# An LSTM tower on one core: embedding prologue rebuilt, embedding slots redistributed, cell values moved to PSUM

## The chip, the core and the metric

The kernel runs on one core of a Trainium2 chip. The metric is the device time of one execution in microseconds. Before the change the median of 3 runs is 1823.07 us (1823.03 to 1824.31).

## What is computed

Tokens `x` (16 rows of 512) index an embedding; each token takes the 9 neighbouring rows of the table, and a linear map gives 64 channels (`h`). Then come a bidirectional LSTM encoder over time, a decoder LSTM whose input is constant, and a small mixture of experts, each added to `h`.

```python
def _L0_tok_ref(x, emb, W, b):
    idx = jnp.clip(x[..., None] + offsets, 0, INP_SIZE - 1)
    out = jnp.einsum('btkh,ohk->bto', emb[idx], W) + b
def step(carry, xw):                       # every LSTM, hidden size 128
    z = xw + h @ U                         # gates i, f, g, o
    c = f * c + i * g
    h = o * jnp.tanh(c)
h = _L0_tok_ref(x, emb, W, b)
h = h + attn(_layernorm(h))                # forward and reverse LSTM, last h of both -> decoder LSTM -> Wo
h = h + ffn(_layernorm(h))                 # router, softmax, top 2 of 6 experts
```

## The kernel before

Everything is written out by hand on five engines, ordered by semaphores. Hidden values lie on the 128 partitions, the batch of 16 on the free axis. A matmul operand in f32 is split into a high and a low f16 part, and each product takes three f16 matmuls (`hi*hi`, `lo*hi`, `hi*lo`). The recurrence of one step of one direction is `recur` (12 matmuls: 8 that want `hhi`, then 4 that want `hlo`), then ScalarE's four gates (`act_step`), VectorE's `forget` (L875, f times c), `cell` (L883, a scan that writes the new c), ScalarE's tanh(c) (`act_cell`, L380), and VectorE's `hidden` (L888 writes `hhi` in f16, L890 the same value as `h32`) and `low` (L895, `hlo = h32 - hhi`).

Stages, in order of time. `d` is the direction: `f` forward, `b` reverse.

- **Prologue.** The embedding works in chunks of 128 tokens; chunks are numbered j from -LEAD = -6. For six chunks (L452, L647, L863) each engine walks through eight slots `h` of its `embed`: GpSimd gathers table rows, TensorE transposes them (L592, L589) into `pA` and `pB`, ScalarE and VectorE make the high and low parts (L396 to L402, `low_rows` L816), TensorE does the 15 products into `pB`, VectorE adds the bias (`hx`, L831) and normalises, TensorE transposes the result, ScalarE stores it in `xT`. The weights of the encoder are split in between (L463, L869). `rows` holds two chunks: the next gather into a half starts after its transposes.
- **Encoder, first half** (256 steps): each iteration of `pair` has 8 steps and 2 directions, so 16 half steps k. The two directions alternate: VectorE does `front(k+1)` (`forget`, `low` of the other direction, `cell`, then one slot of the embedding) and then `hidden(k+1)`. Two chunks are embedded meanwhile, 8 slots each: slot h runs in half step k = h (and h + 8). On VectorE: slot 0 `xn` and `hx`, 1 and 2 statistics, 3 `ve` and the low part of `pB` (`e_r4`), 4 `xn32`, 5 to 7 the low parts of `pA` (128, 128, 256 columns). On TensorE: slots 0, 1, 3, 4 one f32 transpose each, 2 two small ones, 5 to 7 five products each. TensorE does slot h right after the recurrence matmuls of half step h, thus before VectorE reaches its own slot h. 28 iterations are a loop; the last embeddings and the rest of the half follow written out.
- **Encoder, second half** (`pair_apart`, 256 steps): no embedding; both directions in each step. VectorE's order is forget f, cell f, forget b, cell b, hidden f, low f, hidden b, low b.
- **Decoder** (`chunk`, 512 steps in 64 chunks of 8): one direction, c in the PSUM bank `z_f_b`; the experts of the chunk before are worked in between. In step 7, ScalarE does two of three `relu2` (L482) ahead of tanh(c), and VectorE's `exs` (L998) waits for GpSimd's `ex` (L349).

In both halves of the encoder c, tanh(c) and `h32` are SBUF tensors (`cs`, `tc`, `h32`); in the decoder c is in PSUM and the other two are in SBUF.

## Time and profile before

| what | value |
|---|---|
| median of 3 runs | 1823.07 us |
| the profiled execution: time, span of its instructions | 1825.34 us, 1823.5 us |
| busy: TensorE, weight load, VectorE, ScalarE, GpSimd | 1555.4, 1297.9, 1446.0, 1111.0, 256.2 us |
| granted TensorE clock, mean | 0.506 of full |
| prologue | up to the first `hhi` at 38.0 us |
| encoder, first half | 38 to 503 us: 256 steps |
| encoder, second half | 503 to 941 us: 256 steps in 438 us |
| decoder | 945 to 1808 us: 512 steps in 863 us |

The stages come from the first and last start of the groups of instructions and from the busy times by stretch. In a timeline row the first number is the start in us, the second the length; `x2` merges neighbours; brackets show idle time of that engine and what ended it. Lengths of neighbours overlap, since engines take the next instruction before the last has written.

### The profile page before, as it was taken

The page shows a single profiled execution, that of the slowest core. Times are in us where ns is not written, and L with a number is a line of the kernel's source. Part 1 is how long each engine was busy: PE and PEld are TensorE (multiplying, and loading weights), DVE is VectorE, ACT ScalarE, POOL GpSimd, SP SyncE. Part 2 cuts the span into 40 slices and gives each one's busy share as a digit, 9 for nine tenths or more (in the row PEclk, how much of TensorE's full clock was granted, in tenths as well). Part 3 has the DMA queues.
Part 4 walks back from the last instruction along what each step waited for, and adds up shares of the span by engine and source line. Part 5 has one row for each costly group of instructions (what it writes and reads, how often), then busy time and mean ns, then how long its engine had stood idle before and what let it go on. Part 6 is the DMA issues. An engine that isn't in the chain of part 4 may idle for free.

```text
span 1823.5 us, 78427 instructions
## 1 busy us (share of the span) xinstructions
PE 1555.4 (85%) x25216; PEld 1297.9 (71%) x25216; DVE 1446.0 (79%) x9964; ACT 1111.0 (61%) x8726; POOL 256.2 (14%) x341
## 2 busy tenths in 40 slices
PE   5999999999877777777768888888888888888887
PEld 4888888888666666666656777777777777777775
DVE  5999999999788888888876777777777777777776
ACT  4777777777677777777754444444545444445443
POOL 3222222222000000000001111111111111111111
PEclk7555555555555555555555555555555555555555
DMA  3111111111000000000000000000000000000000
GB/s 112 40 39 40 45 39 39 41 44 33 3 1 0 0 0 0 0 0 0 0 1 3 2 3 2 2 3 2 2 3 2 3 2 2 3 2 3 2 2 4
DMA packets 17737, 23.81 MB, mean 13 GB/s; under 512 B 12709, under 2 KB 12710, under 8 KB 17702
## 3 DMA queue, kind: packets, MB, share of 16 engines
q0 software_dynamic: 5120, 18.88, 3.7%
q1 hardware_dynamic: 12582, 4.50, 1.0%
q8 instruction: 18, 0.29, 0.1%
q14 instruction: 17, 0.14, 0.0%
HBM read 21.27 MB, written 2.10 MB: 13 GB/s over the span
## 4 chain that ended last, share of the span: by engine, by line
DVE 36%; issue 32%; PE 14%; ACT 9%; POOL 8%; DVEq 1%; DMA 0%; POOLq 0%; ACTq 0%
PE z_igo_f L521 7%; DVE csf L883 6%; POOL ex L349 6%; DVE csb L883 5%; DVE gfcf L875 5%; DVE hhif L888 4%; DVE rT_lo L816 4%; PE z_f_f L521 3%; ACT gff L365 3%; DVE gfcb L875 3%; DVE h32b L890 3%; ACT tcf L380 2%; PE z_igo_b L521 2%; POOL rstd L347 2%; DVE h32f L890 1%
## 5 line engine op out<-in xcount | busy, mean ns | idle before, releaser
L521 PEld LDWEIGHTS z_igo_f<-hhif,hi 128*128 128x128 f16 x3072 | 222.8, 105 | 315.9 <-DVE hhif L888 301.0
L521 PE MATMUL z_igo_f<-hhif,hi 128*128 128x16 f16 x3072 | 311.5, 182 | 144.1 <-DVE hhif L888 136.1
L365 ACT ACTIVATE gff<-z_f_f 128x16 f32<-128x16 f32 x1024 | 186.3, 182 | 373.1 <-PE z_f_f L521 369.3
L521 PE MATMUL z_igo_f<-hhif,lo 128*128 128x16 f16 x3072 | 288.4, 175 | 0.0
L521 PE MATMUL z_igo_f<-hlof,hi 128*128 128x16 f16 x3072 | 233.9, 175 | 0.0
L521 PEld LDWEIGHTS z_igo_f<-hhif,lo 128*128 128x128 f16 x3072 | 231.2, 109 | 0.0
L888 DVE SCALAR_TENSOR_TENSOR hhif<-gof,tcf 128x16 f16<-128x16 f32 x1024 | 176.9, 173 | 57.6 <-ACT tcf L380 25.9
L875 DVE TENSOR_TENSOR gfcf<-gff,z_f_b 128x16 f32<-128x16 f32 x512 | 87.5, 171 | 144.4 <-ACT gff L365 136.2
L895 DVE TENSOR_TENSOR hlof<-h32f,hhif 128x16 f16<-128x16 f32 x1024 | 179.4, 175 | 26.2
L376 ACT ACTIVATE gof<-z_igo_f 128x16 f32<-128x16 f32 x1024 | 196.6, 192 | 0.0
L521 PE MATMUL z_f_f<-hlof,hi 128*128 128x16 f16 x1024 | 195.9, 191 | 0.0
L367 ACT ACTIVATE gif<-z_igo_f 128x16 f32<-128x16 f32 x1024 | 188.6, 184 | 0.0
L368 ACT ACTIVATE gfcf<-z_igo_f 128x16 f32<-128x16 f32 x1024 | 185.1, 181 | 0.0
L521 PE MATMUL z_f_f<-hhif,hi 128*128 128x16 f16 x1024 | 178.6, 174 | 0.0
L521 PE MATMUL z_f_f<-hhif,lo 128*128 128x16 f16 x1024 | 178.5, 174 | 0.0
L890 DVE SCALAR_TENSOR_TENSOR h32f<-gof,tcf 128x16 f32<-128x16 f32 x1024 | 172.8, 169 | 0.0
L521 PEld LDWEIGHTS z_igo_f<-hlof,hi 128*128 128x128 f16 x3072 | 171.9, 108 | 0.0
L380 ACT ACTIVATE tcf<-z_f_b 128x16 f32<-128x16 f32 x512 | 95.6, 187 | 122.5 <-DVE z_f_b L883 122.5
L349 POOL TENSOR_TENSOR ex<-ebase,dl 128x8 f32<-128x8 f32 x64 | 105.4, 1647 | 446.6 <-DVE dl L995 446.6
L521 PE MATMUL z_igo_b<-hhib,hi 128*128 128x16 f16 x1536 | 151.5, 179 | 2.9 <-DVE hhib L888 0.2
L380 ACT ACTIVATE tcb<-csb 128x16 f32<-128x16 f32 x512 | 111.1, 217 | 68.9 <-DVE csb L883 38.9
L521 PE MATMUL pB<-fxT,w 128*128 128x128 f32 x512 | 149.2, 448 | 4.1 <-ACT fxT L501 0.4
(210 smaller groups left out, 6201.0 us busy)
## 6 DMA issues: line engine op xcount, KB each, us to landing
out_h<-yout SPq DMA_DIRECT2D x64, 32.0 KB
rows<-in_table,idx_c POOLq DMA_INDIRECT x62, 3.6
raw<-in_L_attn_Wd SPq DMA_DIRECT2D x2, 256.0 KB, 5.4
raw<-in_L_attn_Uf SPq DMA_DIRECT2D x1, 256.0 KB, 2.9
raw<-in_L_attn_Ub SPq DMA_DIRECT2D x1, 256.0 KB, 4.2
raw<-in_L_attn_Wf SPq DMA_DIRECT2D x2, 128.0 KB, 5.4
raw<-in_L_attn_Wb SPq DMA_DIRECT2D x2, 128.0 KB, 5.5
raw<-in_L_attn_Ud SPq DMA_DIRECT2D x1, 256.0 KB, 5.4
```

The lines of the kernel that those rows point to most:

```text
L349: nc.gpsimd.tensor_tensor(ex[:], ebase[:], dl[:], ALU.pow).then_inc(f_ex, 1)
L365: a.activation(gf[d][:], z_f[d][:, k * B:(k + 1) * B], ACT.Sigmoid, scale=1 / S).then_inc(af_, 1)
L367: a.activation(gi[d][:, :, 1], z[:, 0:B], ACT.Sigmoid, scale=1 / S)
L368: a.activation(gfc[d][:, :, 0], z[:, B:2 * B], ACT.Tanh, scale=1 / S).then_inc(ai_, 1)
L376: nc.scalar.activation(go[d][:], z[:, 2 * B:3 * B], ACT.Sigmoid, scale=1 / S).then_inc(ao_, 1)
L380: nc.scalar.activation(tc[d][:], c_[:, :, 1], ACT.Tanh).then_inc(at_, 1)
L521: return nc.tensor.matmul(o, l, r, start=start, stop=True, skip_group_check=True)
L875: v.tensor_tensor(gfc[d][:, :, 1], gf[d][:], c_[:, :, 1], ALU.mult).then_inc(dp_, 1)
L883: v.tensor_tensor_scan(c_.rearrange("p b k -> p (b k)"), gi[d][:].rearrange("p b k -> p (b k)"), gfc[d][:].rearrange("p b k -> p (b k)"), ...
L888: v.scalar_tensor_tensor(out=hhi[d][:, s, :], in0=go[d][:], scalar=HS, in1=tc[d][:], op0=ALU.mult, op1=ALU.mult).then_inc(dhi_, 1)
L890: v.scalar_tensor_tensor(out=h32[d][:], in0=go[d][:], scalar=HS, in1=tc[d][:], op0=ALU.mult, op1=ALU.mult).then_inc(dh_, 1)
L895: v.tensor_tensor(hlo[d][:, s, :], h32[d][:], hhi[d][:, s, :], ALU.subtract).then_inc(dlo_, 1)
```

## The change

- **Prologue.** Six buffers of `rows` are gathered ahead with no wait for transposes; `lead(j)` replaces the slots. It transposes into other banks (`lead_t`, `lead_t4`), alternating by chunk, splits all 512 columns at once, orders the steps by engine, and spreads the four weight splits over four rounds. The load of `Ud` and what follows on SyncE's queue waits for the sixth gather.
- **Spreading.** In the first half the embedding's slots hold other work. VectorE: low parts of `pA` in slots 2, 3, 6, 7 (128 columns each), that of `pB` in slot 5. TensorE: `pA` transposes in 0, 1, 4, 5, products 8 in slot 6 and 7 in slot 7; slot 4 waits for VectorE's slot 3 (`e_lo`), slot 6 for VectorE's slot 5 (`e_r4`). ScalarE: the first `rT_hi` of `pA` in slot 2.
- **Loop body.** VectorE's loop in the first half ends one half step later (after `front(i + STEPS, 1)`).
- **PSUM.** tanh(c) and `h32` go to PSUM in the decoder; c, tanh(c) and `h32` go to `pA` (forward) and `pB` (reverse) in the second half of the encoder, after two copies of c.
- **Decoder.** `y1` moves ahead of `hidden` in step 0, `pr` behind it; of the `relu2` in step 7 one stays ahead of tanh(c).

```diff
-        c_dec = z_f[1][:, 0:2 * B].rearrange("p (b k) -> p b k", k=2)
+        def cell_bank(x):
+
+            return (x[:, 0:2 * B].rearrange("p (b k) -> p b k", k=2), x[:, 2 * B:3 * B], x[:, 3 * B:4 * B])
+
+        own = [(cs[d][:], tc[d][:], h32[d][:]) for d in range(2)]
+        late = [cell_bank(pA), cell_bank(pB)]
+        decode = [cell_bank(z_f[1])]
         b_rows = (z_igo[0][1], z_igo[1][1], z_f[1])
+        lead_t = (pA, z_f[0])
+        lead_t4 = (z_igo[0][0], z_igo[1][0])
+        lead_x = z_igo[1][1]
+        lead_row = (2, 3, 4, 5, 0, 1)
...
+            sp.wait_ge(s_rows[lead_row[LEAD - 1]], 16)
             sp.dma_start(raw[:, UD, :], ud).then_inc(s_dec, 16)
...
+            def gather(k):
+
+                chunk = k // 2 if k % 2 == 0 else NCH - 1 - k // 2
+                nc.gpsimd.indirect_dma_start(rows[:, lead_row[k], :], None, table,
+                                             bass.IndirectOffsetOnAxis(ap=idx[:, chunk:chunk + 1], axis=0)).then_inc(s_rows[lead_row[k]], 16)
+
...
+            gather(4)
+            gather(5)
+            pool.wait_ge(s_const, 7)
...
-        def act_cell(d, c_, at_, dc_, n):
+        def act_cell(d, home, at_, dc_, n):
+            c_, t_, _ = home[d]
             nc.scalar.wait_ge(dc_, n)
-            nc.scalar.activation(tc[d][:], c_[:, :, 1], ACT.Tanh).then_inc(at_, 1)
+            nc.scalar.activation(t_, c_[:, :, 1], ACT.Tanh).then_inc(at_, 1)
...
                 if t:
+                    if h == 2:
+                        act.wait_ge(e_t01, c + SEED)
+                        act.wait_ge(e_conv, c + SEED * 5)
+                        nc.scalar.activation(rT_hi[:, q, 0:2 * P], pA[:, 0:2 * P], ACT.Copy, scale=SX).then_inc(e_hi, SEED // 2)
                     if h == 3:
                         act.wait_ge(e_t4, c + SEED * 7)
-                        if not isinstance(c, int) or c > -SEED * (LEAD - 1):
-                            act.wait_ge(e_conv, c + SEED * 5)
                         nc.scalar.activation(rT_hi[0:D, q, 4 * P:5 * P], pB[0:D, 0:P], ACT.Copy, scale=SX).then_inc(e_hi4, SEED)
-                    if h == 5:
+                    if h == 6:
                         act.wait_ge(e_tr, c + SEED * 7)
-                        nc.scalar.activation(rT_hi[:, q, 0:2 * P], pA[:, 0:2 * P], ACT.Copy, scale=SX).then_inc(e_hi, SEED // 2)
-                    if h == 6:
-                        act.wait_ge(e_lo, c + SEED * 6 + SEED // 2)
...
+            def lead_high(j):
+
+                act.wait_ge(e_xn32, SEED * (j + 5))
+                nc.scalar.activation(xn[:, 0:D], xn32[:], ACT.Copy).then_inc(e_xnhi, SEED)
+
+            def lead(j):
+
+                q = j % 2
+                act.wait_ge(e_t4, SEED * (j + 7))
+                if j > 1 - LEAD:
+                    act.wait_ge(e_conv, SEED * (j + 5))
+                nc.scalar.activation(rT_hi[0:D, q, 4 * P:5 * P], lead_t4[q][0:D, 0:P], ACT.Copy, scale=SX).then_inc(e_hi4, SEED)
+                act.wait_ge(e_tr, SEED * (j + 7))
+                nc.scalar.activation(rT_hi[:, q, 0:4 * P], lead_t[q][:], ACT.Copy, scale=SX).then_inc(e_hi, SEED)
+                if j == -LEAD:
                     act.wait_ge(s_row, 1)
                     act.wait_ge(s_clear, 1)
                     for k in range(3):
                         nc.scalar.activation(bpart[0:PARTS, k * 4 * P:(k + 1) * 4 * P], b_rows[k][0:PARTS, :], ACT.Copy).then_inc(s_bpart, 1)
...
+                if 1 - LEAD <= j <= 4 - LEAD:
+                    k = (UF, UB, WF, WB)[j + LEAD - 1]
+                    act.wait_ge(s_lstm, 16 * 6)
+                    nc.scalar.activation(hi[:, k, :], raw[:, k, :], ACT.Copy, scale=S / HS if k in (UF, UB) else S).then_inc(s_whi, 1)
+                if j >= -3:
+                    lead_high(j - 1)
+                if j >= -4:
+                    col = ((NCH - 3) * D - j // 2 * D) if q else j // 2 * D + 2 * D
+                    act.wait_ge(e_hx, SEED * (j + 5))
+                    nc.scalar.activation(h1[:].rearrange("p c d -> p (c d)")[:, col:col + D], hx[:], ACT.Copy).then_inc(e_h1, SEED)
+                if j >= -3:
+                    col = j // 2 * P + 3 * P if q else (NCH - 1) * P - j // 2 * P
+                    act.wait_ge(e_xnT, SEED * (j + 4))
+                    nc.scalar.activation(xT[:, col:col + P], lead_x[:, 0:P // 2].bitcast(F16), ACT.Copy).then_inc(e_xT, SEED)
+
...
                         relu2(i - 1, 0)
-                        relu2(i - 1, 1)
                     if steps:
-                        act_cell(0, c_dec, dat, ddc, i * STEPS + s + 1)
+                        act_cell(0, decode, dat, ddc, i * STEPS + s + 1)
...
                         if s == 7:
+                            relu2(i - 1, 1)
...
-                if t and h < 5:
+                if t and h in (0, 1, 2, 4, 5):
                     if h == 0:
-                        pe.wait_ge(s_rows[q], i * 16 + 64)
-                        if later or j > -LEAD:
-                            pe.wait_ge(e_split, SEED * (j + 6))
+                        pe.wait_ge(s_rows[q], i * 16 + 32)
+                        pe.wait_ge(e_split, SEED * (j + 6))
+                    if h == 4:
+                        pe.wait_ge(e_lo, SEED * (j + 1))
                     if h == 2:
                         nc.tensor.transpose(pB[0:D, 0:P], rows[:, q, (NK - 1) * P:GK], ident[:]).then_inc(e_t4, SEED)
                     else:
-                        m = h if h < 2 else h - 1
+                        m = h if h < 2 else h - 2
                         tr = nc.tensor.transpose(pA[:, m * P:(m + 1) * P], rows[:, q, m * P:(m + 1) * P], ident[:])
-                        if h == 4:
+                        if h == 1:
+                            tr.then_inc(e_t01, SEED)
+                        if h == 5:
                             tr.then_inc(e_tr, SEED)
-                if c and h >= 5:
-                    if h == 5:
+                if c and h >= 6:
+                    if h == 6:
                         pe.wait_ge(e_split, SEED * (j + 6))
                         if t:
                             pe.wait_ge(e_r4, SEED * (j + 7))
                         if x:
                             pe.wait_ge(e_xT, SEED * (j + 4))
-                    for m, k in PRODUCTS[(h - 5) * 5:(h - 4) * 5]:
+                    for m, k in PRODUCTS[(h - 6) * 8:(h - 5) * 8]:
...
+            def lead(j):
+
+                q = j % 2
+                buf = lead_row[j + LEAD]
+                pe.wait_ge(s_rows[buf], 16)
+                if j >= 2 - LEAD:
+                    pe.wait_ge(e_split, SEED * (j + 5))
+                nc.tensor.transpose(lead_t4[q][0:D, 0:P], rows[:, buf, (NK - 1) * P:GK], ident[:]).then_inc(e_t4, SEED)
+                for m in range(NK - 1):
+                    tr = nc.tensor.transpose(lead_t[q][:, m * P:(m + 1) * P], rows[:, buf, m * P:(m + 1) * P], ident[:])
+                tr.then_inc(e_tr, SEED)
+                if j >= 1 - LEAD:
+                    pe.wait_ge(e_split, SEED * (j + 6))
+                    if j >= -4:
+                        pe.wait_ge(e_hx, SEED * (j + 5))
+                    products(1 - q, e_conv, pB[:, 2 * P:2 * P + D])
+                if j >= -3:
+                    pe.wait_ge(e_xn, SEED * (j + 4))
+                    if j > -3:
+                        pe.wait_ge(e_xT, SEED * (j + 3))
+                    nc.tensor.transpose(lead_x[:, 0:P // 2].bitcast(F16), xn[:], ident16[:]).then_inc(e_xnT, SEED)
...
+            pe.wait_ge(e_split, SEED * LEAD)
+            pe.wait_ge(e_xT, SEED * 2)
             for d in range(2):
                 for g in range(4 if d == 0 else 3):
                     seed_input(d, g, 0, P if d == 0 else NCH * P + SEED * B)
+            pe.wait_ge(e_xT, SEED * 3)
...
+                if h == 2 and t:
+                    dve.wait_ge(e_hi, c + SEED + SEED // 2)
+                    low_rows(q, slice(0, P), pA[:, 0:P], P, e_lo0, SEED)
                 if h == 3:
                     if n:
                         if not steps:
                             dve.wait_ge(e_mv, c)
                         v.tensor_scalar(ve[:], mv[:, 1:2], EPS, None, ALU.add).then_inc(e_ve, SEED)
                     if t:
-                        dve.wait_ge(e_hi4, c + 2 * SEED)
-                        low_rows(q, slice(4 * P, 5 * P), pB[0:D, 0:P], D, e_r4, SEED)
+                        low_rows(q, slice(P, 2 * P), pA[:, P:2 * P], P, e_lo, SEED)
                 if h == 4 and n:
                     dve.wait_ge(e_rstd, c)
                     v.tensor_scalar(xn32[:], hx[:], mv[:, 0:1], rstd[:], ALU.subtract, ALU.mult).then_inc(e_xn32, SEED)
                 if t:
                     if h == 5:
-                        dve.wait_ge(e_hi, c + SEED + SEED // 2)
-                        low_rows(q, slice(0, P), pA[:, 0:P], P, e_lo, SEED // 2)
+                        dve.wait_ge(e_hi4, c + 2 * SEED)
+                        if x:
+                            dve.wait_ge(e_xT, c - SEED)
+                        low_rows(q, slice(4 * P, 5 * P), pB[0:D, 0:P], D, e_r4, SEED)
                     if h == 6:
                         dve.wait_ge(e_hi, c + 2 * SEED)
-                        low_rows(q, slice(P, 2 * P), pA[:, P:2 * P], P, e_lo, SEED // 2)
+                        low_rows(q, slice(2 * P, 3 * P), pA[:, 2 * P:3 * P], P, e_lo0, SEED)
                     if h == 7:
-                        low_rows(q, slice(2 * P, 4 * P), pA[:, 2 * P:4 * P], P, e_split, SEED)
+                        low_rows(q, slice(3 * P, 4 * P), pA[:, 3 * P:4 * P], P, e_split, SEED)
...
+                if j >= -4:
+                    dve.wait_ge(e_hx, SEED * (j + 5))
+                    v.bn_stats(st[:], hx[:]).then_inc(e_st, SEED)
+                dve.wait_ge(e_hi, SEED * (j + 7))
+                low_rows(q, slice(0, 4 * P), lead_t[q][:], P, e_split, SEED)
+                if j >= -4:
+                    dve.wait_ge(e_st, SEED * (j + 5))
+                    v.bn_aggr(mv[:], st[:]).then_inc(e_mv, SEED)
+                if j >= -3:
+                    dve.wait_ge(e_xnhi, SEED * (j + 4))
+                    v.tensor_tensor(xn[:, D:2 * D], xn32[:], xn[:, 0:D], ALU.subtract).then_inc(e_xn, SEED)
+                if j >= -4:
+                    dve.wait_ge(e_mv, SEED * (j + 5))
+                    v.tensor_scalar(ve[:], mv[:, 1:2], EPS, None, ALU.add).then_inc(e_ve, SEED)
+                if j >= 2 - LEAD:
+                    k = (UF, UB, WF, WB)[j + LEAD - 2]
+                    dve.wait_ge(s_whi, j + LEAD - 1)
                     prep(v.scalar_tensor_tensor(out=lo[:, k, :], in0=raw[:, k, :], scalar=S / HS if k in (UF, UB) else S, in1=hi[:, k, :],
                                                 op0=ALU.mult, op1=ALU.subtract), False)
+                if j >= -4:
+                    dve.wait_ge(e_rstd, SEED * (j + 5))
+                    v.tensor_scalar(xn32[:], hx[:], mv[:, 0:1], rstd[:], ALU.subtract, ALU.mult).then_inc(e_xn32, SEED)
...
-            def hidden(d, s, at_, dhi_, dh_, n):
+            def hidden(d, s, home, at_, dhi_, dh_, n):
+                _, t_, h_ = home[d]
                 dve.wait_ge(at_, n)
-                v.scalar_tensor_tensor(out=hhi[d][:, s, :], in0=go[d][:], scalar=HS, in1=tc[d][:],
+                v.scalar_tensor_tensor(out=hhi[d][:, s, :], in0=go[d][:], scalar=HS, in1=t_,
                                        op0=ALU.mult, op1=ALU.mult).then_inc(dhi_, 1)
-                v.scalar_tensor_tensor(out=h32[d][:], in0=go[d][:], scalar=HS, in1=tc[d][:],
+                v.scalar_tensor_tensor(out=h_, in0=go[d][:], scalar=HS, in1=t_,
                                        op0=ALU.mult, op1=ALU.mult).then_inc(dh_, 1)
 
-            def low(d, s, dh_, dlo_, n):
+            def low(d, s, home, dh_, dlo_, n):
                 dve.wait_ge(dh_, n)
-                v.tensor_tensor(hlo[d][:, s, :], h32[d][:], hhi[d][:, s, :], ALU.subtract).then_inc(dlo_, 1)
+                v.tensor_tensor(hlo[d][:, s, :], home[d][2], hhi[d][:, s, :], ALU.subtract).then_inc(dlo_, 1)
...
+            def hide(i, k):
+
+                s, d = divmod(k, 2)
+                hidden(d, s, own, at[d], dhi[d], dh[d], i + s + 1)
+
             def pair(i, now, after):
 
-                for k in range(2 * STEPS):
-                    s, d = divmod(k, 2)
-                    hidden(d, s, at[d], dhi[d], dh[d], i + s + 1)
+                for k in range(1, 2 * STEPS):
+                    hide(i, k)
                     if k < 2 * STEPS - 1:
                         front(i, k + 1, *now)
-                    elif after:
-                        front(i + STEPS, 0, *after)
+                if after:
+                    front(i + STEPS, 0, *after)
+                    hide(i + STEPS, 0)
+                    front(i + STEPS, 1, *after)
...
+            dve.wait_ge(e_xT, SEED * NCH)
+            for d in range(2):
+                dve.wait_ge(dc[d], T // 2)
+                v.tensor_copy(late[d][0], own[d][0]).then_inc(s_late, 1)
+            dve.wait_ge(s_late, 2)
...
                     if first:
+                        if s == 0:
+                            dve.wait_ge(f_proj, i)
+                            if second:
+                                dve.wait_ge(f_yres, i - 1)
+                            v.scalar_tensor_tensor(out=y1[:], in0=pA[:, 0:D], scalar=1 / S,
+                                                   in1=h1[:, bass.ds(a, 1), :].rearrange("p c d -> p (c d)"),
+                                                   op0=ALU.mult, op1=ALU.add).then_inc(f_y1, 1)
...
+                        hidden(0, s, decode, dat, ddhi, ddh, n)
+                        low(0, s, decode, ddh, ddlo, n)
+
+                    if second and s == 0:
+                        route(i - 1, 4)
+                        v.tensor_scalar(pr[:], ex[:], exr[:], None, ALU.mult).then_inc(f_route[3], 1)
+                    if first and s == 0:
+                        dve.wait_ge(f_y1, i)
+                        v.bn_stats(st[:], y1[:]).then_inc(f_st, 1)
...
```

## Rows read from the trace of the kernel before

**Rows 1.** The timeline, prologue, TensorE: start us, length us, engine, line, operation.

```profile
7.87 0.66 PE L592 MATMUL pA<-ident,rows 128*128 128x128 f32 x2 [7.87 <-DMA rows<-in_table,idx]
...
35.45 0.23 PE L521 MATMUL z_igo_f<-ones,bpart 128*128 128x64 bf16 x1 [1.31 <-DVE lo L869]
```

**Rows 2.** The timeline, VectorE, one half step of the encoder's first half.

```profile
389.58 0.22 DVE L883 TENSOR_TENSOR_SCAN csb<-gib,gfcb 128x32 f32<-128x32 f32 x1
...
389.79 0.28 DVE L816 SCALAR_TENSOR_TENSOR rT_lo<-pB,rT_hi 64x128 f16<-64x128 f32 x1
390.08 0.17 DVE L888 SCALAR_TENSOR_TENSOR hhib<-gob,tcb 128x16 f16<-128x16 f32 x1
...
390.47 0.22 DVE L883 TENSOR_TENSOR_SCAN csf<-gif,gfcf 128x32 f32<-128x32 f32 x1
```

**Rows 3.** The timeline, TensorE around slot 7 of an embedding, first half.

```profile
392.39 0.19 PE L521 MATMUL z_f_b<-hlob,hi 128*128 128x16 f16 x1
...
392.65 0.24 PE L521 MATMUL pB<-cw_lo,rT_hi 128*128 128x64 f16 x1
392.70 0.24 PE L521 MATMUL pB<-cw_hi,rT_lo 128*128 128x64 f16 x1
...
393.14 0.20 PE L521 MATMUL z_igo_f<-hhif,hi 128*128 128x16 f16 x1
...
393.38 0.17 PE L521 MATMUL z_f_f<-hlof,hi 128*128 128x16 f16 x1
...
393.82 0.45 PE L592 MATMUL pA<-ident,rows 128*128 128x128 f32 x1
```

**Rows 4.** The timeline, VectorE in the same stretch.

```profile
392.16 0.17 DVE L895 TENSOR_TENSOR hlob<-h32b,hhib 128x16 f16<-128x16 f32 x1
...
393.05 0.17 DVE L895 TENSOR_TENSOR hlof<-h32f,hhif 128x16 f16<-128x16 f32 x1
...
393.28 0.40 DVE L816 SCALAR_TENSOR_TENSOR rT_lo<-pA,rT_hi 128x256 f16<-128x256 f32 x1
```

**Rows 5.** The timeline, VectorE over the end of the first half's loop body.

```profile
401.23 0.23 DVE L883 TENSOR_TENSOR_SCAN csf<-gif,gfcf 128x32 f32<-128x32 f32 x1
...
401.49 0.22 DVE L831 SCALAR_TENSOR_TENSOR hx<-pB,convb 128x64 f32<-128x64 f32 x1
401.95 0.18 DVE L888 SCALAR_TENSOR_TENSOR hhif<-gof,tcf 128x16 f16<-128x16 f32 x1 [0.25 <-ACT tcf L380]
```

**Rows 6.** The timeline, VectorE, one step of the encoder's second half.

```profile
938.92 0.16 DVE L888 SCALAR_TENSOR_TENSOR hhif<-gof,tcf 128x16 f16<-128x16 f32 x1
...
940.49 0.23 DVE L883 TENSOR_TENSOR_SCAN csb<-gib,gfcb 128x32 f32<-128x32 f32 x1
940.63 0.17 DVE L888 SCALAR_TENSOR_TENSOR hhif<-gof,tcf 128x16 f16<-128x16 f32 x1
```

**Rows 7.** Instructions of one line: duration ns minimum/median/maximum, first and last start.

```profile
L883 DVE TENSOR_TENSOR_SCAN csf<-gif,gfcf x512: 216/225/226, 37.5 to 940.1; 128x32 f32<-128x32 f32 x171
...
L883 DVE TENSOR_TENSOR_SCAN z_f_b<-gif,gfcf x512: 231/232/234, 945.2 to 1806.6; 128x32 f32<-128x32 f32 x171
```

**Rows 8.** The same view for tanh(c) and for the forget product.

```profile
L380 ACT ACTIVATE tcf<-csf x512: 215/216/218, 37.7 to 940.4; 128x16 f32<-128x16 f32 x171
...
L380 ACT ACTIVATE tcf<-z_f_b x512: 183/183/215, 945.5 to 1807.0; 128x16 f32<-128x16 f32 x171
...
L875 DVE TENSOR_TENSOR gfcb<-gfb,csb x512: 149/172/178, 38.1 to 940.3; 128x16 f32<-128x16 f32 x171
L875 DVE TENSOR_TENSOR gfcf<-gff,z_f_b x512: 153/172/173, 945.0 to 1806.4; 128x16 f32<-128x16 f32 x171
```

**Rows 9.** The timeline, decoder, steps 6 and 7 of a chunk, GpSimd and VectorE.

```profile
1387.20 1.65 POOL L349 TENSOR_TENSOR ex<-ebase,dl 128x8 f32<-128x8 f32 x1 [7.01 <-DVE dl L995]
...
1388.89 0.16 DVE L998 TENSOR_REDUCE exs<-ex 128x1 f32<-128x8 f32 x1
1389.06 0.18 DVE L888 SCALAR_TENSOR_TENSOR hhif<-gof,tcf 128x16 f16<-128x16 f32 x1
```

122 lines of the change are left out of this document (59 added, 63 removed).

## The prediction

> **What bounds the kernel now.** I read the stage times first (the table above), then in each stage the timeline, since busy shares say little here: no engine is full, and the chain of waits spreads over VectorE, TensorE, ScalarE and GpSimd. Each stage is a small cycle that repeats some 256 or 512 times, so 10 ns on its longest loop are 2.6 or 5 us and 10 ns beside it are nothing. The question for each edit is on which loop it lies.
>
> *First half of the encoder.* A half step takes 0.89 us (scan 389.58 to scan 390.47, [rows 2]). The loop is scan, tanh on ScalarE, `hhi` 0.50 after the scan, `h32`, forget and scan of the other direction 0.39 after `hhi`. It stays in SBUF. Beside it runs TensorE's path: `hhi`, `hlo`, matmul, gate. It has about 0.1 us to spare: behind slot 6 the matmul on `hlo` starts 0.23 after `hlo` (392.16 to 392.39), behind slot 7 it takes 0.33 (393.05 to 393.38), so it is 0.10 late, and the stage keeps its beat all the same [rows 3, 4]. I take 0.105 for the whole margin: the gate that follows ends 0.18 + 0.03 later, about when VectorE reaches the forget product. Sixteen half steps are 14.24 us, an iteration takes 14.55 (407 us for 28): the 0.31 above is VectorE's slot 0, which has two operations (about 0.08, once), and the loop's branch: scan 401.23 to `hhi` 401.95 is 0.72 instead of 0.50 [rows 5].
>
> *Second half.* A step takes 1.71 (938.92 to 940.63, [rows 6]). Two loops are about equal. One goes through tanh(c) of the forward direction. The other is VectorE's own order: `hhi` f, `h32` f, `hlo` f, `hhi` b, `h32` b, `hlo` b, then TensorE, the gate b, forget b and scan b (938.92 to 940.49 in all), and `hhi` f again 0.14 behind scan b, which is VectorE's distance from a scan to an independent operation [rows 6]. This second loop holds no tanh.
>
> *Decoder.* 863/512 = 1.685 a step. In steps 2 and 3 TensorE holds the recurrence back a little (the transpose of `fx`, then two f32 products), and in step 7 GpSimd does.
>
> **The change part by part.** The sum is made against the profiled execution (1825.3 us, span 1823.5), and the difference is then put on the median, 1823.1.
>
> *Prologue: -9.0 us.* From the first transposes at 7.87 to the first seeds at 35.45 there are six rounds of 4.6 us [rows 1]. In the new order a round is bound by one ring: TensorE's transposes (five, 1.3 us by the pitch behind 7.87), ScalarE's high part of 512 columns (0.6, from 0.4 for 256), VectorE's low part (0.65), statistics and `xn` (0.45), and TensorE's small transpose, behind which the next transposes queue (0.4): 3.4 us for the last three. The first three are shorter (2.7), as they have no normalising. 7.9 + 3 x 2.7 + 3 x 3.4 + 0.3 gives 26.5 for the seeds instead of 35.45. The gathers are hidden: they are issued about 1.3 us apart, and the last lands about when its round begins. The wait put before `Ud` on SyncE's queue delays all loads behind it by some 8 us; nothing wants them before the end of the first half, 450 us later. Range -7 to -11.
>
> *Loop body on VectorE: -3.2 us.* The branch now follows slot 1. From `hx` to `hhi` over the branch is 0.46 [rows 5]; slot 1's operation starts 0.14 behind the scan, so `hhi` comes at 0.60 instead of 0.50. The excess is 0.10 instead of 0.22: -0.12 x 27.
>
> *Spreading on VectorE and ScalarE: 0, -0.5 at best.* Each slot has at most 0.28 us of low parts, which fits before `hhi` as slot 3 does today (389.79 + 0.28 against 390.08, [rows 2]); slot 2 waits for ScalarE's 256 columns, as slots 5 and 6 do now.
>
> *Spreading on TensorE: +20 us.* This is the term that speaks against the change. First, slot 7 has seven products instead of five: 2 x 0.053 [rows 3] on top of the 0.10 that already fill the margin. Second, slot 6 waits for `e_r4`, which VectorE now makes in its slot 5. TensorE reaches a slot 0.40 behind the scan before it: slot 7 begins at 392.65, and the scan of half step 6 is 0.14 + 0.89 before 393.28, at 392.25 [rows 3, 4]. VectorE starts `low_rows` 0.21 to 0.28 behind that scan (0.21 is the row at 389.79) and needs 0.28; TensorE starts 0.14 behind the end, by 393.28 + 0.40 against 393.82 [rows 3, 4]. So slot 6 begins at about 0.64, eight products take 0.43, the 8 matmuls on `hhi` 0.24: the matmul on `hlo` starts at 1.31 instead of 1.03 (`hhi` 0.50, `hlo` 0.30 later, 0.23), 0.28 late, of which 0.17 show in scan 7. Queued behind the waiting product on TensorE are just these recurrence matmuls. TensorE goes on late: 0.26 from this matmul to slot 7 (392.39 to 392.65), 0.60 for seven products (0.49 for five, 392.65 to 393.14), 0.24 (393.14 to 393.38) [rows 3], so the matmul for half step 8 starts at 2.41 instead of 1.92, 0.49 late, less 0.105: 0.37. By slot 0 (one f32 transpose, 0.24) it has caught up. 2 chunks x 29 iterations = 58 times 0.35 = +20.3 us. Bounds: if only the two extra products count, 0.09 x 58 = +5; with everything at the late end, +25.
>
> *Two copies of c at the half: +0.5*, about two VectorE operations and their waits, once.
>
> *Second half: +5.1 us.* No row shows ScalarE writing to PSUM. But tanh(c) is not on VectorE's own loop, so what it gains ends at `hhi` f, which stands behind scan b. What counts is VectorE writing `h32` to PSUM, twice in the loop. The scan shows it: 216 to 226 ns into SBUF, 231 to 234 into PSUM [rows 7]; I take 10 ns. Reading c in PSUM costs nothing: the forget product takes 172 ns either way [rows 8]. 2 x 0.010 x 256 = +5.1. Range 0 (a short write is no dearer) to +7.
>
> *Decoder: -11.6 us.* tanh(c) reads PSUM 33 ns faster than SBUF (183 against 216, [rows 8]). For the write I take the same 33 as the nearest row; the bounds are 0 and a third more, 45. `h32` costs +10 ns. Of the eight steps of a chunk the gain of tanh counts in four (0, 1, 4, 5); in steps 2 and 3 TensorE sets the pace and in 6 and 7 GpSimd does (below), while the 10 ns count in five: 50 - 4 x 33 = -82 ns. In step 7 two `relu2` hold tanh back, and with one of them gone tanh would be in time; but `exs` waits for `ex` from GpSimd (1387.20 + 1.65), starts at 1388.89 and stands ahead of `hhi` on VectorE, which follows 0.08 later at best: 1388.97 instead of 1389.06, -0.09 [rows 9]. Moving `pr` and `y1` takes some 0.01 from the step after. -0.19 x 61 = -11.6. With nothing gained from the write it would be -3.3, with 45 ns -14.
>
> Sum: -9.0 - 3.2 - 0.3 + 20.3 + 0.5 + 5.1 - 11.6 = +1.8 us. 1823.1 + 1.8 = **1825**.
>
> The forget product reads c from SBUF and from PSUM in the same 172 ns [rows 8]. The Trainium skill, "Perfetto Trace Analysis", section "Optimizing Scalar/DVE Operations", gives VectorE about 60 ns of access on SBUF and 125 on PSUM, and ScalarE 93 and 51. By that rule the sum's term for the second half would be several times larger; the trace disagrees on VectorE's reads and agrees on ScalarE's (33 ns where the page has 42).
>
> **The rivals.** *R1, TensorE's margin is larger than I read, or `e_r4` comes before TensorE needs it:* the first half then keeps its beat but for the extra products, +5 instead of +20: 1810. For it: slots 3 of TensorE are empty now and TensorE's transpose at 393.82, 0.14 late as well, costs little [rows 3]; against it: TensorE can't run ahead, every half step it waits for `hhi`. Chance 0.27.
>
> *R2, writing short operands to PSUM costs VectorE nothing:* second half 0, decoder 3 us better: 1817. For it the forget product's equal times, against it the scan's 7 to 12 ns. Chance 0.13.
>
> *R3, the other side: ScalarE's write to PSUM gains nothing.* Place: tanh(c) to `hhi` in the decoder, where tanh is on the loop in half of the steps. Price: 82 + 50 ns x 61 = 8 us: 1833. It decides from a gain below 15 ns a write, where the decoder's steps stop getting shorter. For it: no row shows the write; against it: the read is 33 ns faster. Chance 0.14.
>
> *R4, VectorE's accesses to PSUM are dear in both operands and results:* three accesses more in each loop of the second half at the scan's 12 ns, and as much in the decoder: 256 x 0.036 + 512 x 0.024, 21 us instead of 8: 1838. The equal 172 ns speak against it. The Trainium skill's page named above would have it so, at a higher price. Chance 0.06.
>
> **How the numbers follow.** The forecast's own case has 0.40 and by its bounds runs from 1819 to 1831. The range over the cases leaves out the ends of R1 and R4: 1806 to 1837. The measurement can tell 0.2% (3.6 us). Faster: R1, R2 and 0.06 of the forecast's case, 0.46. Slower: R3, R4 and 0.15, 0.35. Same: 0.19.
>
> **What would show it.** Right: first seeds near 26.5 us; an iteration of the first half near 15.1 us with the `hlo` matmuls behind slots 6 and 7 0.3 and 0.5 us late; `hlo` to `hlo` of the second half 10 ns longer each and a step of 1.73; decoder tanh near 150 ns and steps 0 and 1 near 1.64, step 6 to 7 near 1.70. Wrong: an iteration below 14.5 us (the margin), a second half below 438 us (the write is free, or the loop without tanh isn't the longest), tanh at 183 ns.

## The result, and the profile after

The median is 1808.14 us (1807.85 to 1808.96, 4 runs) beside 1823.21 us before: a ratio of 0.9917, 95% interval 0.9905 to 0.9929, so 15.1 us or 0.8% faster. The forecast was 1825, practically no change. The profiled execution took 1808.19 us with a span of 1806.3; that of before had a span of 1823.5 and lay 2.1 us above its median, so the spans differ by 17.2. The stages below are differences between starts of `hhi` in VectorE's timeline and share out 16.7 of those 17.2; the other 0.5 lies behind the decoder's last `hhi`.

| stage | before | after | difference | forecast |
|---|---|---|---|---|
| prologue, to the first `hhi` | 37.96 | 28.85 | -9.1 | -9.0 |
| first half, with the seam behind it | 465.0 | 473.4 | +8.4 | +17.3 |
| second half | 437.7 | 433.5 | -4.2 | +5.1 |
| decoder | 861.5 | 849.7 | -11.8 | -11.6 |

Two stages came as forecast and two did not. TensorE's granted clock is 0.506 on average in both traces, and by stretch it is alike too: 1.00 (2.4 GHz) up to 20 us and 0.50 (1.2 GHz) from 22 us on. For some executions of the kernel before that were not kept as a trace the record gives 1.0 for the whole, at the same times (1825.2 to 1825.5 us beside 1825.6 and 1825.8 on one chip), so a different clock is not what separates the kernels.

The prologue first, in TensorE's timeline (columns as in [rows 1]). The seeds begin at 26.33 instead of 35.45; the forecast had 26.5. The first `hhi`, 28.85 here, lies between 28.3 and 29.6 in the twelve traces below, all with this same prologue, so the -9.1 is good to about 1 us.

```profile
8.65 0.39 PE L713 MATMUL z_igo_f<-ident,rows 128*64 128x128 f32 x1 [8.65 <-DMA rows<-in_table,idx]
...
26.33 0.24 PE L570 MATMUL z_igo_f<-ones,bpart 128*128 128x64 bf16 x1 [0.44 <-DVE lo L978]
```

The new kernel's first half, TensorE's timeline in slots 6 and 7 of a chunk (it answers to [rows 3]):

```profile
374.04 0.23 PE L570 MATMUL pB<-cw_hi,rT_hi 128*128 128x64 f16 x1
...
374.70 0.17 PE L570 MATMUL z_f_b<-hlob,hi 128*128 128x16 f16 x1
...
374.94 0.24 PE L570 MATMUL pB<-cw_hi,rT_lo 128*128 128x64 f16 x1
...
375.78 0.17 PE L570 MATMUL z_f_f<-hlof,hi 128*128 128x16 f16 x1
```

VectorE's timeline in the same stretch ([rows 4]):

```profile
373.45 0.22 DVE L1000 TENSOR_TENSOR_SCAN csb<-gib,gfcb 128x32 f32<-128x32 f32 x1
373.70 0.28 DVE L899 SCALAR_TENSOR_TENSOR rT_lo<-pB,rT_hi 64x128 f16<-64x128 f32 x1
...
374.25 0.22 DVE L1013 TENSOR_TENSOR hlob<-h32b,hhib 128x16 f16<-128x16 f32 x1
374.39 0.21 DVE L1000 TENSOR_TENSOR_SCAN csf<-gif,gfcf 128x32 f32<-128x32 f32 x1
...
375.22 0.17 DVE L1013 TENSOR_TENSOR hlof<-h32f,hhif 128x16 f16<-128x16 f32 x1
375.35 0.23 DVE L1000 TENSOR_TENSOR_SCAN csb<-gib,gfcb 128x32 f32<-128x32 f32 x1
...
376.43 0.22 DVE L1000 TENSOR_TENSOR_SCAN csf<-gif,gfcf 128x32 f32<-128x32 f32 x1
```

The stall that was forecast is there. Slot 6's products begin 0.06 behind VectorE's `e_r4` part (373.98 to 374.04), the `hlo` matmuls come 0.45 and 0.56 us behind `hlo` instead of 0.23, and the scans 0.94, 0.96 and 1.08 apart instead of 0.89.

The loop's end of the first half in VectorE's timeline ([rows 5]): the branch is no longer in front of `hhi` f, which follows the scan by 0.51 (383.80 to 384.31).

```profile
383.80 0.23 DVE L1000 TENSOR_TENSOR_SCAN csf<-gif,gfcf 128x32 f32<-128x32 f32 x1
383.95 0.20 DVE L909 TENSOR_TENSOR xn<-xn 128x64 f16<-128x64 f32 x1
384.06 0.22 DVE L914 SCALAR_TENSOR_TENSOR hx<-pB,convb 128x64 f32<-128x64 f32 x1
384.31 0.18 DVE L1006 SCALAR_TENSOR_TENSOR hhif<-gof,tcf 128x16 f16<-128x16 f32 x1
```

One step of the second half in VectorE's timeline ([rows 6]) takes 1.70 instead of 1.71 (with the loop's last step the means are 1.700 and 1.716).

```profile
918.77 0.16 DVE L1006 SCALAR_TENSOR_TENSOR hhif<-gof,pA 128x16 f16<-128x16 f32 x1
918.83 0.18 DVE L1008 SCALAR_TENSOR_TENSOR pA<-gof,pA 128x16 f32<-128x16 f32 x1
919.05 0.17 DVE L1013 TENSOR_TENSOR hlof<-pA,hhif 128x16 f16<-128x16 f32 x1
...
920.33 0.23 DVE L1000 TENSOR_TENSOR_SCAN pB<-gib,gfcb 128x32 f32<-128x32 f32 x1
920.47 0.16 DVE L1006 SCALAR_TENSOR_TENSOR hhif<-gof,pA 128x16 f16<-128x16 f32 x1
```

Instructions of three lines of the new kernel, durations minimum/median/maximum (before: [rows 7, 8]): tanh(c) fell from 216 and 183 to 168 ns, the scan of the second half rose from 225 to some 232, and `h32` into PSUM takes 172 to 179 instead of 168.

```profile
L407 ACT ACTIVATE z_f_b<-z_f_b x512: 168/168/168, 940.6 to 1790.2; 128x16 f32<-128x16 f32 x171
...
L407 ACT ACTIVATE pA<-pA x256: 168/168/168, 502.1 to 935.5; 128x16 f32<-128x16 f32 x128
...
L1000 DVE TENSOR_TENSOR_SCAN pA<-gif,gfcf x256: 231/233/233, 501.8 to 935.2; 128x32 f32<-128x32 f32 x128
...
L1008 DVE SCALAR_TENSOR_TENSOR pA<-gof,pA x256: 170/179/180, 502.4 to 935.8; 128x16 f32<-128x16 f32 x128
L1008 DVE SCALAR_TENSOR_TENSOR pB<-gob,pB x256: 171/172/173, 502.7 to 936.2; 128x16 f32<-128x16 f32 x128
```

The decoder's chunk fell from 13.490 to 13.304 us. In step 7 ([rows 9]), by VectorE's timeline of the new kernel, `exs` still stands ahead of `hhi`, 0.08 before it, as forecast:

```profile
1258.29 0.16 DVE L1136 TENSOR_REDUCE exs<-ex 128x1 f32<-128x8 f32 x1
1258.37 0.16 DVE L1006 SCALAR_TENSOR_TENSOR hhif<-gof,z_f_b 128x16 f16<-128x16 f32 x1
```

### The profile page after: what moved, and what is told of

Read it like the earlier page. It is cut to its first block, busy times and chain, and to the rows that moved or that the text cites. A ratio compares the mean times of both kernels' runs of the same rounds, so it can differ in the third digit from the quotient of the medians.

```text
span 1806.3 us, 78360 instructions
## 1 busy us (share of the span) xinstructions
PE 1549.5 (86%) x25216; PEld 1291.5 (72%) x25216; DVE 1444.7 (80%) x10012; ACT 1093.4 (61%) x8720; POOL 257.4 (14%) x337
## 4 chain that ended last, share of the span: by engine, by line
issue 30%; PE 29%; DVE 26%; POOL 8%; ACT 6%; DVEq 0%; DMA 0%; POOLq 0%; ACTq 0%
PE z_igo_f L570 11%; POOL ex L375 6%; PE z_f_f L570 5%; PE z_igo_b L570 5%; DVE gfcf L991 4%; ACT gff L391 4%; PE pB L570 4%; DVE pB L1000 3%; DVE pA L1000 3%; DVE hhif L1006 3%; PE pA L642 2%; POOL rstd L373 2%; DVE gfcb L991 2%; DVE csf L1000 1%; DVE csb L1000 1%
## 5 line engine op out<-in xcount | busy, mean ns | idle before, releaser
L407 ACT ACTIVATE z_f_b<-z_f_b 128x16 f32<-128x16 f32 x512 | 86.0, 168 | 123.9 <-DVE z_f_b L1000 122.8
L570 PE MATMUL z_igo_b<-hhib,lo 128*128 128x16 f16 x1536 | 144.0, 174 | 0.0
L373 POOL TENSOR_TENSOR rstd<-ve,halfneg 128x1 f32<-128x1 f32 x64 | 35.0, 547 | 746.1 <-DVE ve L1175 746.1
L1000 DVE TENSOR_TENSOR_SCAN z_f_b<-gif,gfcf 128x32 f32<-128x32 f32 x512 | 118.7, 232 | 17.5
L570 PEld LDWEIGHTS z_igo_b<-hhib,hi 128*128 128x128 f16 x1536 | 119.5, 106 | 14.6 <-DVE hhib L1006 11.8
```

What stands on the lines that cost most here:

```text
L373: nc.gpsimd.tensor_tensor(rstd[:], ve[:], halfneg[:], ALU.pow).then_inc(f_rstd, 1)
L407: nc.scalar.activation(t_, c_[:, :, 1], ACT.Tanh).then_inc(at_, 1)
L570: return nc.tensor.matmul(o, l, r, start=start, stop=True, skip_group_check=True)
L1000: v.tensor_tensor_scan(c_.rearrange("p b k -> p (b k)"), gi[d][:].rearrange("p b k -> p (b k)"), gfc[d][:].rearrange("p b k -> p (b k)"), ...
```

## The experiments

The stages follow one another and hardly touch, so one kernel can carry an edit in each. All start from the new kernel; e3, e7, e8, e9, e11 and e12 have e1's old spreading besides. Half step k is the distance from the `hhi` of k to that of k + 1, in a loop of the first half. *Iteration* is one of the first half's loop (16 half steps), *step* one of the second half without its loop's last, *last* the last one of eight, *chunk* one of the decoder; all are means of `hhi`'s distances. Ratios are to the kernel before, on the same chip; "one run" stands where a kernel was executed once. Kernels with the same first half agree within 0.006 us an iteration, except e8, which is 0.03 below e1 and e12 for no reason that the runs show.

| kernel | first half | iteration | second half | step | last | decoder | chunk | ratio (95%) |
|---|---|---|---|---|---|---|---|---|
| before | 465.0 | 14.545 | 437.7 | 1.711 | 1.753 | 861.5 | 13.490 | 1 |
| new | 473.4 | 14.809 | 433.5 | 1.699 | 1.705 | 849.7 | 13.304 | 0.9917 (0.9905-0.9929) |
| e1_old_spread | 461.3 | 14.385 | 436.6 | 1.699 | 1.807 | 849.4 | 13.300 | 0.9858 (0.9842-0.9874) |
| e2b_r4_early | 465.7 | 14.528 | 433.5 | 1.700 | 1.705 | 849.7 | 13.304 | 0.9876 (0.9859-0.9892) |
| e3_eight_seven | 466.4 | 14.550 | 436.3 | 1.697 | 1.810 | 850.4 | 13.315 | one run |
| e4_c_only | 473.9 | 14.806 | 434.0 | 1.701 | 1.707 | 854.9 | 13.385 | 0.9939 (0.9922-0.9955) |
| e5_c_tanh | 473.9 | 14.811 | 428.8 | 1.681 | 1.686 | 847.3 | 13.267 | one run |
| e6_own_h32 | 473.4 | 14.812 | 440.8 | 1.710 | 1.862 | 856.2 | 13.406 | one run |
| e7_xn_pad | 464.7 | 14.483 | 433.7 | 1.700 | 1.706 | 849.4 | 13.300 | 0.9870 (0.9853-0.9886) |
| e8_best | 460.8 | 14.354 | 428.8 | 1.681 | 1.686 | 847.5 | 13.270 | 0.9811 (0.9797-0.9824) |
| e9_unrotated | 465.9 | 14.572 | 436.7 | 1.699 | 1.809 | 849.5 | 13.302 | one run |
| e10_pad3 | 474.2 | 14.811 | 433.6 | 1.699 | 1.709 | 849.6 | 13.304 | one run |
| e11_five_seven_three | 461.9 | 14.386 | 429.0 | 1.682 | 1.686 | 847.4 | 13.268 | 0.9809 (0.9796-0.9823) |
| e12_tanh_only | 461.6 | 14.381 | 429.3 | 1.683 | 1.687 | 847.6 | 13.273 | one run |

**What the spreading costs.** The embedding's slots are put back as in the kernel before, on all engines (waits and counts likewise); for TensorE:

```diff
-                if t and h in (0, 1, 2, 4, 5):
+                if t and h < 5:
...
-                if c and h >= 6:
+                if c and h >= 5:
...
-                    for m, k in PRODUCTS[(h - 6) * 8:(h - 5) * 8]:
+                    for m, k in PRODUCTS[(h - 5) * 5:(h - 4) * 5]:
```

> Spreading undone (slots of the embedding as in the kernel before), new prologue, rotated loop body and PSUM homes kept. Theory A: the spreading cost much (the excess of half steps 5 to 7 and 13 to 15, 0.59 us an iteration) and the rotated loop body gained more than the 3.2 us forecast, since its branch is hidden wholly: an iteration of the first half goes from 14.81 to 14.3 us, the first half from 473.4 to about 458, the median from 1808 to about 1793. Rival B: the loop body gained the 3.2 us of the forecast and no more: an iteration of 14.42, the first half about 462, the median about 1797. Rival C: the spreading costs nothing and the 8 us longer first half come from the rotated body: 473, 1808.

An iteration of 14.385 and 12.1 us off the stage: the spreading costs that much. It lies between theories A and B, nearer to B. The second half became 3 us longer, though nothing in it was changed, which no theory had (below, the loop's place); it is part of why the median is 1799.5 (before on this chip: 1825.4).

**Products or wait.** First the wait alone. VectorE's slots 4 and 5 change places, and ScalarE's copy to `xT` goes to slot 5, behind `e_r4`:

```diff
-                if h == 4 and n:
+                if h == 5 and n:
                     dve.wait_ge(e_rstd, c)
...
-                    if h == 5:
+                    if h == 4:
                         dve.wait_ge(e_hi4, c + 2 * SEED)
-                        if x:
-                            dve.wait_ge(e_xT, c - SEED)
                         low_rows(q, slice(4 * P, 5 * P), pB[0:D, 0:P], D, e_r4, SEED)
...
-                if x and h == 4:
+                if x and h == 5:
```

> New kernel with the low part of the fifth block (e_r4) in VectorE's slot 4 and xn32 in slot 5; ScalarE's copy to xT goes to its slot 5, behind e_r4. TensorE's slot 6 has then not to wait for e_r4; the eight and seven products stay. Theory W (of the 0.42 us by which an iteration of 14.81 is longer than with the old spreading, 0.165 are the products and the other 0.26 the wait): an iteration of 14.55, the first half 7.5 us shorter, the median 7 us shorter. Rival X (the 0.26 come from the transposes in slots 4 and 5 or from VectorE's own slots): an iteration stays above 14.7.

Then the old spreading with the new division of the products (`PRODUCTS[(h - 6) * 8:(h - 5) * 8]` in slots 6 and 7):

> Spreading undone, but with the fifteen products in slots 6 and 7 (eight and seven) instead of five in each of slots 5, 6 and 7. Theory W: an iteration is at most 0.1 us longer than with the whole spreading undone. Rival P: 0.3 us longer or more.

An iteration of 14.528 against 14.809, and of 14.550 against 14.385: the wait carries 0.28 us, the products 0.165. Theory W holds in the first run; in the second the result is nearer to it than to P, though above its 0.1. A first form of the first edit left ScalarE's copy where it was and gave no result, since ScalarE and VectorE would then have read one PSUM bank with nothing to order them. For it W had been put at 14.4 or less and P above 14.65; the 14.528 lies between. In e2b's timeline slot 6 starts with the engine's beat, 0.40 behind the scan at 367.21 instead of 0.59:

```profile
367.61 0.24 PE L572 MATMUL pB<-cw_hi,rT_hi 128*128 128x64 f16 x1
...
368.28 0.19 PE L572 MATMUL z_f_b<-hlob,hi 128*128 128x16 f16 x1
...
369.38 0.17 PE L572 MATMUL z_f_f<-hlof,hi 128*128 128x16 f16 x1
```

By half steps, the products' run (e3) shows where the margin lies: eight products in slot 6 cost nothing (half step 6 at 0.888), seven in slot 7 make half step 7 1.027 instead of 0.904.

**Rotation of the loop body.** The old spreading with `pair` as in the kernel before:

```diff
-                for k in range(1, 2 * STEPS):
+                for k in range(2 * STEPS):
                     hide(i, k)
...
-                if after:
-                    front(i + STEPS, 0, *after)
-                    hide(i + STEPS, 0)
-                    front(i + STEPS, 1, *after)
+                    elif after:
+                        front(i + STEPS, 0, *after)
```

> Old spreading and VectorE's loop body of the first half as before (the back edge behind slot 0 of the next chunk, not behind slot 1). Theory B (the rotation gains 0.16 us an iteration, 4.5 us in all, not the 3.2 forecast): 14.545 us an iteration, the first half 465 to 466. Rival (the rotation gains nothing; the 0.16 come from ScalarE's or GpSimd's side of the change): 14.385 as with the rotated body.

14.572, and the stage 4.6 us longer than with the rotated body (465.9 to 461.3). The half step with the branch falls from 1.125 to 0.905, and 0.04 comes up in the first of the next iteration (0.888 to 0.932). Whether that 0.04 is the branch's isn't shown, since half step 8, where no branch lies, has 0.935 too. The loop also begins at another instruction of VectorE's program in this run, 110 instead of 117. In the kernel before it begins at 125, and its branch half step is 1.123 there, so the place doesn't explain the gain.

**The homes of c, tanh(c) and `h32`.** c alone in PSUM, in both later stages:

```diff
-        late = [cell_bank(pA), cell_bank(pB)]
-        decode = [cell_bank(z_f[1])]
+        late = [(cell_bank(pA)[0], tc[0][:], h32[0][:]), (cell_bank(pB)[0], tc[1][:], h32[1][:])]
+        decode = [(cell_bank(z_f[1])[0], tc[0][:], h32[0][:])]
```

> New kernel with c alone in PSUM in the second half and in the decoder; tanh(c) and h32 in SBUF. Theory I (VectorE issues the next operation sooner when an operand is read from PSUM, and so gains in the second half): a step of the second half is 1.715 again, as before, the stage 437.5 us; decoder tanh 183 ns again and a chunk 13.40 us (before 13.49, less the 0.09 of relu2), so the decoder is 6 us longer than the new one and the median about 1818. Rival: the gain of the second half is that of c alone: a step stays at 1.70, the median about 1814.

Theory I fell: the step stays at 1.70, and the median is the rival's 1814. The decoder's chunk is 13.385, so moving `relu2`, `y1` and `pr` is worth 0.105 (0.095 in the step with `relu2`, 0.011 behind it; forecast 0.09 and 0.01), and tanh(c) and `h32` the other 0.081. Next with tanh(c) in PSUM too, `h32` in SBUF (`cell_bank(pA)[1]` and so on in the same lines):

> New kernel with c and tanh(c) in PSUM, h32 in SBUF, in the second half and in the decoder. Theory F (h32's write to PSUM is free for the loop, tanh's write gains 15 ns): second half 433.5 to 434 us, decoder chunk 13.30 us, as in the new kernel. Rival (h32's PSUM write costs 10 ns in five steps of a chunk): a chunk of 13.25, and the second half 5 us shorter.

Here theory F fell, and the rival is right: without `h32` in PSUM a step is 1.681 (new kernel 1.700) and the second half 4.7 us shorter; a chunk is 0.037 shorter, 2.4 us in all (the rival had 0.05). Then everything in SBUF in the second half, and c and `h32` in PSUM in the decoder (`late = own`; the two copies are gone):

> New kernel with c, tanh(c) and h32 in SBUF in the second half (the two copies at the half gone), and with tanh(c) in SBUF, c and h32 in PSUM in the decoder. Theory T (in the second half the loop through tanh(c) of the forward direction was the longer of the two by 12 ns, and reading c from PSUM takes 32 ns off it, so that VectorE's own loop is left): a step of 1.712 in place of 1.700, tanh 216 ns, the stage 437 us. Rival (c's home is nothing; the gain came from where the code lies): 433.5. Decoder: a chunk of 13.385, as with c alone, if h32's write is free; 13.43 if it costs 10 ns.

Tanh takes 216 ns again and a step 1.710, 0.009 above c alone, as theory T has it. The trace shows its place too, though not at `hhi` f, which stands 0.14 behind scan b in all of these kernels. From the end of tanh f to `h32` f there are 125 ns (median) in the kernel before and in e6, and 125 is also what the decoder shows in the steps in which `hhi` has to wait for tanh (kernel before, tanh(c) in SBUF). With c alone in PSUM (e4) it is 138: `h32` f no longer waits. The stage, 440.8, is longer than its 437 by the last step of the loop (1.862; 1.753 in the kernel before with the same instructions, see the loop's place below). The decoder's 13.406 is between both expectations: 0.02 for `h32`, where new kernel and e5 gave 0.037. Last, in the second half tanh(c) alone in PSUM, on the kernel with the old spreading and the loop at 707 (e8 below):

```diff
+        late_bank = [cell_bank(pA), cell_bank(pB)]
+        late = [(cs[d][:], late_bank[d][1], h32[d][:]) for d in range(2)]
```

> As the kernel with the old spreading, h32 in SBUF and the loop at 707, but in the second half tanh(c) alone in PSUM: c stays in SBUF. Two terms are told apart that were only seen together. Theory V: VectorE issues hhi, h32 and hlo 5 ns sooner each when tanh(c) is read from PSUM, whatever c's home (hhi to h32 of the backward direction 0.080 instead of 0.086), and ScalarE's tanh, which reads c in SBUF and writes PSUM, takes 216 - 15 = 201 ns; the loop through tanh(c) is then the longer one again, 1.712 - 0.015 = 1.697 less what h32 and hlo give back on the way, so a step between 1.685 and 1.697 us. Rival: VectorE gains only where c is in PSUM too: a step of 1.71.

1.683: theory V, and a little more than it promised (1.685 to 1.697), since the write alone takes tanh to 187 ns, not 201. With a tanh as long as in e4 (184 ns) a step is 0.018 shorter than there, so this gain isn't tanh's length but lies on VectorE. From e4 to e5 the distances `hhi` to `h32` and `h32` to `hlo` fall from 67 and 202 to 62 and 198 ns on the forward side and from 85 and 203 to 80 and 198 on the reverse side (medians), 19 ns together; in e12 they are 63, 198, 81 and 197. Tanh by its line, first with c alone in PSUM (e4):

```profile
L407 ACT ACTIVATE tcf<-pA x256: 184/184/185, 502.0 to 935.9; 128x16 f32<-128x16 f32 x128
```

In this kernel (e12), tanh, and VectorE's `h32`, 164 ns where it was 168:

```profile
L408 ACT ACTIVATE pA<-csf x256: 187/187/189, 490.7 to 919.9; 128x16 f32<-128x16 f32 x128
...
L1003 DVE SCALAR_TENSOR_TENSOR h32f<-gof,pA x256: 163/164/165, 491.0 to 920.2; 128x16 f32<-128x16 f32 x128
```

VectorE's timeline of a step with c and tanh(c) in PSUM (e5) shows where the 18 ns of `h32` lie: `h32` f to `hlo` f is 0.20 here and 0.22 in the new kernel (918.83 to 919.05), and likewise shorter on the other side.

```profile
915.99 0.16 DVE L1006 SCALAR_TENSOR_TENSOR hhif<-gof,pA 128x16 f16<-128x16 f32 x1
916.05 0.17 DVE L1008 SCALAR_TENSOR_TENSOR h32f<-gof,pA 128x16 f32<-128x16 f32 x1
916.25 0.17 DVE L1013 TENSOR_TENSOR hlof<-h32f,hhif 128x16 f16<-128x16 f32 x1
...
917.67 0.16 DVE L1006 SCALAR_TENSOR_TENSOR hhif<-gof,pA 128x16 f16<-128x16 f32 x1
```

**Where the loop lies.** The last step of the second half's loop was 1.81 with the old spreading, with the same instructions in the loop. Only their place on VectorE had moved, from instruction 707 of its program to 702. To bring the loop back to 707, nine waits already met were put ahead of the loop (and `xn` was moved to slot 1 in the first half):

```diff
-            dve.wait_ge(s_late, 2)
+            for _ in range(10):
+                dve.wait_ge(s_late, 2)
```

> Old spreading (first half at 14.385 us an iteration), with two more edits. First, VectorE's subtraction to xn goes from slot 0 to slot 1 of a chunk: if the excess of half steps 0, 8 and 9 (45 ns each) is that of two operations in slot 0, an iteration is 14.25 to 14.3, 3 us less over the stage; if slot 1 then pays the same, nothing changes. Second, nine waits that are already met stand ahead of VectorE's loop of the second half, so that the loop begins at the same instruction number as in the new kernel (707 instead of 702). Theory L (the last step of that loop takes 1.81 instead of 1.705 us since the branch's fetch depends on where the loop lies): 1.705 again, the second half 433.4 instead of 436.6. Rival: 1.81 as before. With both: a median about 6 us below that with the old spreading alone.

Theory L holds: 1.706, and 433.7 for the stage. The other edit cost 0.10 an iteration (14.483), as the half steps 8 and 9 stay at 0.93 and 0.94 and half step 0, where the branch lies, rises to 1.01. So the median didn't fall by 6 us as expected: the ratio is 0.9870 beside e1's 0.9858. Then five such waits on the new kernel, which put its loop at 710:

> New kernel with waits that are already met ahead of VectorE's loop of the second half, so that the loop begins at instruction 710 instead of 707 and nothing else changes. Theory L (the branch's price goes by where the loop lies: 707 and 714 were cheap, 702 and 704 were 0.10 us dearer): the last step of the loop goes from 1.705 to 1.81 or stays, by whether 710 is like 702 in steps of eight; the gap in VectorE's branch instructions is 0.29 us where it is dear and 0.19 where it is cheap, and nothing else in the stage moves.

1.709: cheap. So places 702 (three kernels) and 704 (e6) were dear, 706 (e2b), 707, 710 and 714 (the kernel before) cheap. That this goes in steps of eight is ruled out by 702 and 710; the rule itself stays open. VectorE's timeline shows it in the last step between `hlo` b and the forget product, 0.47 us in e1:

```profile
914.30 0.17 DVE L1007 TENSOR_TENSOR hlob<-pB,hhib 128x16 f16<-128x16 f32 x1
914.77 0.17 DVE L985 TENSOR_TENSOR gfcf<-gff,pA 128x16 f32<-128x16 f32 x1 [0.30 <-ACT gff L391]
```

And 0.37 us in the new kernel:

```profile
922.82 0.17 DVE L1013 TENSOR_TENSOR hlob<-pB,hhib 128x16 f16<-128x16 f32 x1
923.19 0.17 DVE L991 TENSOR_TENSOR gfcf<-gff,pA 128x16 f32<-128x16 f32 x1 [0.19 <-ACT gff L391]
```

**All that gained, together.** Old spreading, c and tanh(c) in PSUM, `h32` in SBUF, the loop at 707:

> Old spreading, c and tanh(c) in PSUM but h32 in SBUF (second half and decoder), and nine met waits ahead of VectorE's loop of the second half so that it begins at instruction 707. If the terms measured apart add up: first half 461, second half 429, decoder 847 us, a median some 18 to 20 us below that of the new kernel (ratio to the kernel before 0.981). Rival: the terms hide one another, and it is no better than the old spreading alone (ratio 0.986).

The terms add up: a ratio of 0.9811, 1789.24 us, 19 us below the new kernel and 34 below the one before. A further division of the products, `PRODUCTS[(0, 5, 12)[h - 5]:(5, 12, 15)[h - 5]]`:

> As the kernel with the old spreading, h32 in SBUF and the loop at 707, but with five, seven and three products in slots 5, 6 and 7 instead of five each. Eight products in slot 6 cost nothing (half step 6 at 0.888 us) while seven in slot 7 made half step 7 0.12 longer; so with three in slot 7 half step 7 should be at 0.89 (from 0.905), and e_conv comes 0.1 us sooner, so that half step 8 should be at 0.89 instead of 0.935: an iteration of 14.385 falls by 0.1 or somewhat more, 3 us in all. Rival: slot 6's two more products are paid in half step 6 or 7, and nothing is gained.

Half step 7 fell to 0.887, but half steps 8 and 0 are 0.950, where they were 0.935 and 0.93 in e1, and half step 9 stays at 0.935. A ratio of 0.9809 is no difference: the rival's total, though half steps 6 and 7, where it put the price, don't pay it. So the last products were not what held slot 0 up; what does is open.

## Why the prediction was wrong

The sum of the terms, +1.8 us, was 17 us off the medians' difference and 19 off that of the spans; the range, 1806 to 1837, just reached the result. Two steps failed: the first half came out 8.9 us below its forecast, most of it TensorE's term for the spreading, and the second half 9.3 below, since tanh(c) was held to be off the longest loop. In the first half the runs chain up: 465.0 before, 465.9 with the copies, the old spreading and the old loop body (e9), 461.3 with the loop body (e1), 473.4 with the spreading. Step by step:

- **Prologue**, -9.0: measured -9.1, in part by luck. The first transposes came at 8.65, not 7.9; the first three rounds took 6.6 us together (8.65 to 15.18) instead of 8.1, and the last three with the start of the seeds 11.2 (15.18 to 26.33) instead of 10.5. The misses cancel.
- **Loop body**, -3.2: -4.6 (e9 to e1). The mechanism was right; the term was mis-sized. Of the branch's excess of 0.22 at most 0.04 is left, not 0.10.
- **Spreading on VectorE and ScalarE**, 0 to -0.5: not measured apart; it is part of the 12.1 below.
- **Spreading on TensorE**, +20.3: this term failed by 8 us. "2 chunks x 29 iterations = 58 times 0.35" was 0.70 an iteration; e1 and the new kernel differ by 0.424, 12.1 us.

  The chain was read nearly right. Its second number, 0.49 late, counts from the undisturbed beat, not from an `hlo` that is late itself. Counted so (half step 4 as the start, 0.889 a half step), the two `hlo` matmuls are 0.22 and 0.41 late in the first chunk and 0.17 and 0.36 in the second, against 0.28 and 0.49. Most of this lies in the distance from `e_r4` to the product, taken as 0.14 and measured as 0.06; in the second chunk VectorE's `e_r4` part starts 0.05 sooner besides. The margin of 0.105 was right: 0.41 and 0.36 less 0.105 are 0.305 and 0.255, and half steps 5 to 7 and 13 to 15 are over the beat by 0.32 and 0.27, 0.59 in all, 0.295 a chunk. (The text's own 0.49 less 0.105 is 0.385, where it says 0.37 and then takes 0.35.)

  The rest was an omission: the old order has an excess of its own, half steps 0, 8 and 9 at 0.93 and 7 and 15 at 0.904 in e1, 0.16 in all, and with the new spreading it is gone (half steps 0, 8 and 9 at 0.889) or lies in half steps that are long anyway. At half steps 0 and 8 a late TensorE covers it: in e3, with products alone moved, both are at 0.89. Half step 9 stays at 0.935 there and is 0.889 in e2b, so its 0.045 is a gain of the other moved slots; no run says of which. The prediction had 0.08 of such an excess before it (VectorE's slot 0) and didn't ask whether the stall would cover it. Of the two parts of the term, the products were sized rightly (0.165 an iteration; forecast 2 x 0.09) and the wait was not (0.28; 0.52).
- **Two copies**, +0.5: the seam grew from 2.23 to 2.53, +0.3; e9 is 0.9 longer than the kernel before, the seam (2.60) included, and the rest of it is open.
- **Second half**, +5.1: -4.2. "2 x 0.010 x 256" for `h32`'s write was right as far as it went: 1.681 to 1.700 (e5 to new) is 0.0185 a step, 4.7 us. Wrong was "tanh(c) is not on VectorE's own loop, so what it gains ends at `hhi` f". First, of the "two about equal" loops the one through tanh(c) was the longer, by some 10 ns: c in PSUM takes tanh from 216 to 184 and the step from 1.711 to 1.701, and the loop closed at `h32` f, not at `hhi` f (125 ns behind tanh, 138 when freed). Secondly, tanh(c) is on VectorE's own loop after all, as an operand: `hhi` and `h32`, which read it, are followed sooner, and the step falls by another 20 ns (e4 to e5). Together -0.030 against +0.0185, a step of 1.699: 224 times -0.012 is -2.7 us. The loop's last step falls by more, from 1.753 to 1.705, 32 times -0.048 or -1.5 us.
- **Decoder**, -11.6: -11.8, by wrong parts. `relu2`, `y1` and `pr` gave 0.105 a chunk as forecast (0.09 and 0.01). Tanh's write gained 15 ns on top of the read (183 to 168), not 33, but the operand in PSUM gave VectorE 9 ns a step as well (`hhi` to `h32` 92 to 88, `h32` to `hlo` 203 to 198). The gain counts in five steps (0, 1, 4, 5 and 7, 24 to 29 ns each), not in four, and step 6 is 14 ns longer. So tanh(c) brought 0.118 (13.385 to 13.267) against the forecast's 4 x 0.033 = 0.132. `h32` cost 0.037 instead of 0.050.

R1's time, 1810, is nearest to the result by luck: TensorE's margin is what the prediction took, and `e_r4` does come late; the first half cost 12 us by the spreading, not 5. R2 is refuted (`h32`'s write costs 4.7 us in the second half). R3 is refuted too, though tanh's gain of 15 ns a write lies at its bound: the decoder's steps did get shorter. R4 is refuted, since reading tanh(c) from PSUM made the steps shorter.

The Trainium skill, "Perfetto Trace Analysis", section "Optimizing Scalar/DVE Operations", has ScalarE cheaper on PSUM and VectorE dearer. The runs agree on ScalarE in direction: 216 ns with both ends in SBUF, 184 reading PSUM, 187 writing it, 168 with both. On VectorE they agree for the write of `h32` and disagree for the read of tanh(c): from PSUM it made the step shorter, not longer.

## What to carry to other kernels

An edit in a stage whose pace two nearly equal loops set must be priced on both, and an operand's home changes the pitch of the engine that reads it, not only the duration of the one that writes it: read distances between starts, not lengths. When a stall is added to an order that already has excesses, ask which of these it will cover; here up to 0.16 of 0.59 us came back in this way. A bundle of edits deserves a run for each, since this one contained 12 us of loss in the spreading and 7 us in `h32` that the gains covered.

## What was not expected of the hardware

VectorE's loop branch cost 0.10 us more or less by the place of the loop in the program, with not one instruction in it changed (1.706 to 1.81 for the last step; from the branch instruction to the next one in the trace 0.19 to 0.21 us or 0.29 to 0.30, in every iteration of a kernel the one or the other), so an edit elsewhere can move a stage by 3 us. Tanh's two gains from PSUM, 32 ns for the read and 29 for the write, give only 48 together. Nine waits already met cost about 0.7 us once at the half (the seam, `hhi` of step 255 to 256, is 3.25 in e7, e8, e11 and e12 and 2.59 to 2.60 in e1, e3 and e9). Part of it may not be the waits', for in e2b, without any, the seam is 2.79 where the new kernel has 2.53.
